# Moving ScalarE's evacuations between the two exp pairs of a group in a bidirectional Mamba block with a feed-forward gate

### What does this kernel compute?

```python
def _mamba(x, win, wconv, bconv, wx, wdt, bdt, Alog, Dp, wout):   # D_INNER 2048, D_STATE 16, SEQ 2048
    xz = x @ win.T
    u, z = jnp.split(xz, 2, axis=-1)
    u = silu(conv1d_causal(u, wconv) + bconv)          # 4 taps
    dbc = u @ wx.T
    dt, Bm, Cm = split(dbc)                            # 64, 16, 16
    delta = softplus(dt @ wdt.T + bdt)
    A = -jnp.exp(Alog)
    dA = jnp.exp(delta[..., None] * A)
    dBu = (delta * u)[..., None] * Bm[:, :, None, :]
    def step(h, t):
        dA_t, dBu_t, C_t = t
        h = dA_t * h + dBu_t
        return (h, jnp.einsum('bdn,bn->bd', h, C_t))
    _, ys = lax.scan(step, h0, (dA, dBu, Cm))
    y = (ys + u * Dp) * jax.nn.silu(z)
    return y @ wout.T

xn = layernorm(x)
s = concat([mamba(xn, forward weights), flip(mamba(flip(xn), backward weights))]) @ wproj.T + bproj
g = silu(relu(xn @ Wq1.T + b1) @ Wq2.T + b2)           # Wq: weights quantised to -1, 0, 1
out = x + s * g
```

### Which lines change?

In a group, ScalarE's other work (evacuations of background products, of u, z, the convolution and dbc, the softplus pair, the correction `fix_b`, and the quantisation passes) stood behind the second pair of exps. It now stands between the first pair and the state copy `h_carry`, which is followed by the second pair. Most of it also moves on by one group: u's copy and the softplus exp to the third group, ln and the dbc copy to the fourth, the silus to the first group of the next step. The background unit is emitted at the head of a group, ahead of `y_acc`, and no longer at its end; in the six steps that make a dbc (the last one aside) it is left out in two of the four groups. The second feed-forward product's columns begin in the first group of a step, output columns pause for two groups, and dbc goes through another PSUM bank.

```diff
@@ wseq (order of the weight loads)
-            wseq += [("u", a) for a in us[:1]]
+            wseq += [("u", a) for a in us]
             if s + 1 < NSTEP:
                 wseq.append(("z", s + 1))
-            wseq += [("u", a) for a in us[1:]]
@@ pe_units()
-                    while gslot[0] != 3:
+                    while gslot[0] != 0 or jnow[0]:
                         yield None
...
                         yield (3, lambda c=c, dm=dm, part=part: out_unit(c, dm, part, st))
+                    if snow[0] <= NSTEP - LEAD:
+                        yield None
+                        yield None
...
-                    yield (1, lambda dm=dm, part=part: half_unit(dm, part))
+                    yield (1 if part else 4, lambda dm=dm, part=part: half_unit(dm, part))
@@ for s in range(NSTEP): for g in range(NG):
+            jnow[0] = jd not in (None, 2 * NCH - 1)
...
                 exp_dA(G, 0)
                 exp_dA(G, 1)
+
+                for f in act_evacs:
+                    f()
+                act_evacs.clear()
+                if g == 0 and s >= 1:
+                    for a in u_of[s - 1][:1]:
+                        u_silu(a)
+                    for a in u_of[s - 1][1:]:
+                        u_silu(a, MB)
+                    z_silu(s)
+                    for f in silu_evacs:
+                        f()
+                    silu_evacs.clear()
+                elif g == 1:
+                    if carried(s + 1):
+                        fix_b(s + 1)
+                elif g == 2:
+                    for a in us:
+                        u_evac(a)
+                    if s + 2 < NSTEP:
+                        delta_exp(s + 2)
+                    if jd == 2 * NCH - 1:
+                        dbc_evac(jd, MU)
+                elif g == 3:
+                    if s + 2 < NSTEP:
+                        delta_ln(s + 2)
+                    if jd not in (None, 2 * NCH - 1):
+                        dbc_evac(jd, MB)
+
+                for _ in range((0, 2 if s > 8 else 1, 1, 1)[g] if s else 0):
+                    f = next(act_it, None)
+                    if f is not None:
+                        f()
                 if G >= 1:
                     h_carry(G - 1)
+                exp_dA(G, 2)
+                exp_dA(G, 3)
+
+                slab_poll()
...
+                if len(us) < 2 and (jd in (None, 2 * NCH - 1) or g in (0, 3)):
+                    background()
+                    if un[0] is not None and un[0] != "end" and un[0][0] == 4:
+                        background()
+                    if un[0] is not None and un[0] != "end" and un[0][0] == 3:
+                        if s > NSTEP - LEAD or g % 2:
+                            background()
+                    elif posts:
+                        posts.pop(0)()
...
                     for a in us[:1]:
                         u_mm(a)
+                    for a in us[1:]:
+                        u_mm(a, MB)
+                    if jd == 2 * NCH - 1:
+                        dbc_mm(jd, MU)
                     if s >= 1:
                         gate(s - 1)
                 elif g == 1:
-                    if jd is not None:
-                        dbc_mm(jd, MC)
-                    for a in us[1:]:
-                        u_mm(a, MB)
+                    if jd not in (None, 2 * NCH - 1):
+                        dbc_mm(jd, MB)
...
-                exp_dA(G, 2)
-                exp_dA(G, 3)
                 scan(G, 1)
-
-                for f in act_evacs:
-                    f()
-                act_evacs.clear()
-                if g == 0:
-                    if s + 2 < NSTEP:
-                        delta_exp(s + 2)
-                    if carried(s + 1):
-                        fix_b(s + 1)
-                elif g == 1:
-                    for a in us:
-                        u_evac(a)
-                    if s + 2 < NSTEP:
-                        delta_ln(s + 2)
-                    if jd is not None:
-                        dbc_evac(jd, MC)
-                elif g == 3:
-                    for a in us[:1]:
-                        u_silu(a)
-                    for a in us[1:]:
-                        u_silu(a, MB)
-                    if s + 1 < NSTEP:
-                        z_silu(s + 1)
-                    for f in silu_evacs:
-                        f()
-                    silu_evacs.clear()
...
-                for _ in range((1, 1, 2 if s > 12 else 1, 0)[g] if s else 0):
-                    f = next(act_it, None)
-                    if f is not None:
-                        f()
-
-                slab_poll()
...
-                if len(us) < 2:
-                    background()
-                    if un[0] is not None and un[0] != "end" and un[0][0] == 3:
-                        if g % 2 or s > NSTEP - LEAD:
-                            background()
-                    elif posts:
-                        posts.pop(0)()
...
```

More of the change, by code:

```diff
@@ L1184, in build_program @@
         gslot = [0]
+        jnow = [False]
         snow = [0]
@@ L1300, in build_program @@
                 exp_dA(G, 1)
+                for f in act_evacs:
[29 more added lines that the diff above has]
+                        f()
                 if G >= 1:
                     h_carry(G - 1)
+                exp_dA(G, 2)
+                exp_dA(G, 3)
+                slab_poll()
+                if drip:
+                    drip.pop(0)()
+                if s in (1, 2) and g == 0:
+                    ln_chunk(s + 1, (MB,))
+                if len(us) < 2 and (jd in (None, 2 * NCH - 1) or g in (0, 3)):
[7 more added lines that the diff above has]
+                        posts.pop(0)()
+                if s == NSTEP - 1 and g == 1:
+                    assert un[0] == "end"
+                    y_load(0, 1, 1, 0, NET - 1)
                 if g == 0:
@@ L1391, in build_program @@
                     q_load(1)
-                for _ in range((1, 1, 2 if s > 12 else 1, 0)[g] if s else 0):
-                    f = next(act_it, None)
-                    if f is not None:
-                        f()
-                slab_poll()
[L1398 to L1401, removed]
-                if len(us) < 2:
-                    background()
-                    if un[0] is not None and un[0] != "end" and un[0][0] == 3:
-                        if g % 2 or s > NSTEP - LEAD:
-                            background()
-                    elif posts:
-                        posts.pop(0)()
-                if s == NSTEP - 1 and g == 1:
-                    assert un[0] == "end"
-                    y_load(0, 1, 1, 0, NET - 1)
         GL = NSTEP * NG - 1
```

### What does the profiler show before the change?

The page is one execution under the profiler, slowest core; times in us unless marked ns, Lnnn a source line. Parts: engine busy times, 40 slices in busy tenths (PEclk is TensorE's granted clock), DMA queues, the critical chain, the costliest instruction groups (busy, mean ns, idle before and its releaser), DMA issues.

```text
span 3584.2 us, 37023 instructions; the slowest of 8 cores (3563.2 to 3584.2 us)
## 1 busy us (share of the span) xinstructions
PE 2355.6 (66%) x8944; PEld 907.7 (25%) x9124; DVE 3108.7 (87%) x1979; ACT 2481.7 (69%) x4080; POOL 2349.6 (66%) x1641
## 2 busy tenths in 40 slices
PE   5446666666655466567667777777677767677765
PEld 2212222222211122222222222222222223232222
DVE  4779878888789898899889998999889998899997
ACT  4567877888777887777767776766766766555662
POOL 2457766766566676677767766676667766666773
PEclk9667988888876778778889998888989988886787
DMA  9467867554453345633234323322223243554423
GB/s 225 120 119 154 160 131 154 118 136 136 123 145 96 108 116 122 169 107 85 69 99 122 96 82 96 106 77 79 78 77 109 89 131 106 153 150 132 136 52 113
DMA packets 329908, 418.79 MB, mean 117 GB/s; under 512 B 76000, under 2 KB 250720, under 8 KB 318432
## 3 DMA queue, kind: packets, MB, share of 16 engines
q1 hardware_dynamic: 301728, 381.11, 37.0%
q0 software_dynamic: 26960, 34.91, 7.3%
q10 hardware_dynamic: 1008, 0.40, 0.0%
HBM read 374.42 MB, written 76.81 MB: 126 GB/s over the span
## 4 chain that ended last, share of the span: by engine, by line
DVE 30%; ACT 25%; PE 22%; issue 17%; POOL 3%; DMA 2%; SPq 0%; ACTq 0%; DVEq 0%; another core or an unknown queue 0%; POOLq 0%
DVE hb L657 16%; ACT ps L609 14%; DVE hb L682 11%; PE ps L373 6%; PE ps L703 6%; PE ps L997 3%; POOL hb L581 2%; ACT L609 2%; PE ps L423 2%; ACT L447 2%; DVE yb L712 2%; PE ps L911 1%; DMA Bsl<-bc_scr 1%; ACT zb L458 1%; PE ps L502 1%
## 5 line engine op out<-in xcount | busy, mean ns | idle before, releaser
L581 POOL TENSOR_TENSOR hb<-du,Bsl 128x1024 bf16<-128x1024 bf16 x1024 | 2156.0, 2121 | 1062.2 <-DVE hb L682 1001.7
L657 DVE TENSOR_TENSOR_SCAN hb<-ps,hb 128x1024 bf16<-128x1024 f32 x1024 | 2318.1, 2280 | 334.4 <-ACT ps L609 192.4
L609 ACT ACTIVATE ps<-delta,A_sb 128x511 f32<-128x511 bf16 x2048 | 1312.2, 676 | 243.3 <-DVE hb L657 241.3
L703 PE MATMUL ps<-hb,ident 128*128 128x512 bf16 x2000 | 660.7, 461 | 1053.4 <-DVE hb L682 1012.5
L682 DVE TENSOR_TENSOR hb<-hb,Csl 128x2048 bf16<-128x2048 bf16 x512 | 622.2, 1215 | 33.7 <-POOL hcar L670 28.9
L703 PEld LDWEIGHTS ps<-hb,ident 128*128 128x128 bf16 x2048 | 188.1, 106 | 1459.5 <-issue 1367.6
L373 PE MATMUL ps<-xn,win 128*128 128x512 bf16 x1874 | 534.5, 433 | 5.6 <-issue 2.6
L911 PE MATMUL ps<-xn,slab 128*128 128x512 bf16 x1004 | 277.3, 423 | 26.0 <-ACT big L920 22.7
L934 PE MATMUL ps<-big,slab 128*128 128x512 bf16 x1002 | 275.8, 421 | 12.6 <-ACT ev L946 11.0
L373 PEld LDWEIGHTS ps<-xn,win 128*128 128x128 bf16 x1920 | 201.5, 110 | 300.0 <-issue 155.2
L673 ACT ACTIVATE hcar<-hb 128x4 f32<-128x4 bf16 x288 | 59.2, 206 | 279.2 <-DVE hb L657 275.3
(11 more groups left out here) (91 smaller groups left out, 1784.1 us busy)
## 6 DMA issues: line engine op xcount, KB each, us to landing
win<-winq SPq DMA_DIRECT2D x176, 256.0 KB, 2.8
arena<-w1t_sl SPq DMA_DIRECT2D x64, 512.0 KB, 6.4
slab<-w1q SPq DMA_DIRECT2D x32, 1024.0 KB, 5.6
arena<-w2t_sl SPq DMA_DIRECT2D x64, 512.0 KB, 5.7
slab<-w2q SPq DMA_DIRECT2D x32, 1024.0 KB, 5.6
slab<-wp_scr SPq DMA_DIRECT2D x24, 1024.0 KB, 6.5
winq<-win SPq DMA_DIRECT2D x64, 256.0 KB, 2.7
Bsl<-bc_scr SPq DMA_DIRECT2D x32, 512.0 KB, 7.2
```

What stands on the lines that cost most here:

```text
L581: e.tensor_mul(out=o, in0=a1, in1=Bsl[:, (q % 5) * 2048 + h_ * 1024: (q % 5) * 2048 + (h_ + 1) * 1024] .rearrange("p (n t) -> p n t", n=2) ...
L609: a=A_sb[:, col:col + 1]: e.activation(out=o, in_=d, func=AF.Exp, scale=a), sA)
L657: scan_v[pi] = b.op("vector", lambda e, h=h, a=a: e.tensor_tensor_scan(out=h, data0=a, data1=h, initial=0.0, op0=ALU.mult, op1=ALU.add), sV)
L703: e.matmul(out=bank(YB), lhsT=ident[:], rhs=r, start=False, stop=sp), sPE if n == GN - 1 else None)
```

### What were the times without the change?

| | |
|---|---|
| time, median of 3 (lowest to highest) | 3587.24 us (3577.44 to 3648.71) |
| profiled execution: its time, its span | 3586.08 us, 3584.2 us |
| TensorE busy | 2355.6 us (66%) |
| VectorE busy | 3108.7 us (87%) |
| ScalarE busy | 2481.7 us (69%) |
| GpSimd busy | 2349.6 us (66%) |
| chain that ended last | DVE 30%, ACT 25%, PE 22%, issue 17% |

### Faster or slower?

Run time went down by 7.5%.

The changed kernel takes 3312 us where the kernel before takes about 3580 us: ratio 0.9252, 95% interval 0.9214 to 0.9289, 268 us less. The forecast was 3482 us, 3425 to 3560. The profiled execution of the changed kernel was a disturbed one (3376 us, TensorE's granted clock 0.80 to 0.82 where undisturbed runs have 0.87), so its waits on TensorE read somewhat high.

The account below looks back on a forecast made before the run. VectorE bounds the steady steps; 259 us of idle time won less 120 us for longer lists gives 139 us, taken as 105 us after GpSimd waits. Predicted 3482 us, range 3425 to 3560.

Parts of the forecast that it names:

- 259 us of VectorE's idle time end on the exps and the state copy: VectorE's idle time before the scans: of 334 us, 192 end on the exps and 67 on ScalarE's state copy.
- The order of TensorE's queue hardly changes: TensorE's queue: its order stays nearly the same, while ScalarE takes each product half a group to a group later.
- These waits nearly vanish: ScalarE's in-order waits at unfinished products (first feed-forward product, silus' table load, dbc copy): 250 us nearly gone.
- No work is added: All engines: the change adds no work, and the table loads stay.
- The new place leaves 3.1 us, so the longer lists stall the scans by 100 to 150 us: ScalarE between the exp pairs: 3.1 us free; third and first groups' lists too long, 100 to 130 us likely, 150 worst.
- Some of it turns into waits on GpSimd: Part of the 139 us gain becomes waits on GpSimd, so the gain is taken as 105 us.

### Why was the prediction right in its direction and too small?

**Main cause.** VectorE, the bounding engine, lost 259 us before the scans because ScalarE, which runs in order, stood at products that TensorE had not finished, and its exps came late (on core 0 such waits cover 246 of the scans' 263 us); in the changed kernel VectorE's waits behind ScalarE are about 43 us (25.8 and 2.7 us before the scans, 14.3 us before the C products). The new order puts more time between each product and its evacuation. Two pairs of runs show that the products' lateness costs the time: in the kernel before, with no list moved, cutting the z product, which the convolution and a background unit wait behind, to a quarter took the time to 0.972 (101 us less); with the silus alone put back into the changed kernel, the scans waited 85 us for the exps, and with the z product also cut, same list and same place, 16 us (times 0.979 and 0.962 of the kernel before; VectorE's product behind the sum over states, the gate, then waited 140 and 170 us). The new places alone are not enough: with all lists there but the background's products half a group closer, the kernel took 1.067 of the time before. The rest of the 268 us is read from the traces.

**"259 us of VectorE's idle time end on the exps and the state copy": right.** This term was the right one, and its causes were the ones named. The prediction listed the waits by ScalarE's time: the first feed-forward product (105 us), the silus (86), dbc (59). By what they made the scans wait on core 0 they are 70, 46 and 50 us; wproj times wout, which it left out, has 32. A wait costs what it makes the bounding engine wait, and that differs from list to list: ScalarE's 76 us at softplus on that core cost 14 us, its 60 us at dbc 50.

**"The order of TensorE's queue hardly changes": wrong for the background.** Its unit stood behind the z product and the convolution at the end of a group, and stands at the head of the group now, ahead of them. With this moved alone, ScalarE's wait at the first feed-forward product went from 105 to 0.9 us, but softplus, whose product now stands behind it, waited 280 us and not 81, and the kernel took 1.014 of the time before.

**"These waits nearly vanish": true of two.** The three fell from 105, 86 and 59 us to 49, 15 and 13.

**"No work is added": right.** VectorE's and ScalarE's busy times moved by under 20 us.

**"The new place leaves 3.1 us, so the longer lists stall the scans by 100 to 150 us": wrong, and the step that failed.** 120 us was taken off the gain for this; about 43 us of waits behind ScalarE are left, and little of that is the lists' length: of the scans' 45 us on core 0, 39 follow a wait at a background product. The window was counted short: between the scan that frees the first pair's banks and the scan that needs the second pair there are two C products, not one. (In the order of the loops one is right for the second group alone.) The timeline of the changed kernel's third group on core 0 shows it (start us, us, engine, line; L656 is the scan, L681 the C product, L608 the exps):

```profile
338.94 1.20 DVE L681 TENSOR_TENSOR hb<-hb,Csl 128x2048 bf16<-128x2048 bf16 x1
339.12 1.30 ACT L608 ACTIVATE ps<-delta,A_sb 128x511 f32<-128x511 bf16 x2 [0.61 <-DVE hb L656]
340.05 4.47 DVE L656 TENSOR_TENSOR_SCAN hb<-ps,hb 128x1024 bf16<-128x1024 f32 x2
...
340.35 0.58 ACT L895 ACTIVATE ev<-ps 128x512 bf16<-128x512 f32 x1
340.83 0.59 ACT L401 ACTIVATE uraw<-ps 128x512 bf16<-128x512 f32 x1
...
343.85 2.51 ACT L608 ACTIVATE ps<-delta,A_sb 128x511 f32<-128x511 bf16 x4
344.43 1.20 DVE L681 TENSOR_TENSOR hb<-hb,Csl 128x2048 bf16<-128x2048 bf16 x1
345.55 2.29 DVE L656 TENSOR_TENSOR_SCAN hb<-ps,hb 128x1024 bf16<-128x1024 f32 x1
```

From the first exps at 339.12 to the scan at 345.55 are 6.4 us; less two pairs of exps of 1.3 us, 3.8 us are free. The list takes 3.4 us (340.42 to 343.85), although its durations add to 4.1 us: neighbours start 0.48 us apart and take 0.58. The scan is not late. The Trainium skill (ScalarE: Activation LUTs, What ACT_TABLE_LOAD costs) says that back-to-back activations overlap by about 93 ns; the trace agrees with 0.10 us.

**"Some of it turns into waits on GpSimd" (34 us off): wrong.** The scans' waits for GpSimd fell, from 55.8 + 17.0 to 47.7 us, and the C products' from 32 to 23 us.

**The sum with measured sizes.** VectorE's waits behind ScalarE fell by 259 - 43 = 216 us and those for GpSimd by 25 + 9 us. One wait that the prediction put at nothing grew by 51 us, from 16 to 67: the gate's. Together 199 us, of the 209 us by which the profiled span fell (3584.2 to 3374.8 us). The other 59 us of the 268 stand in no trace that was kept, so they are not assigned.

**What stays open.** The shares of the softplus, dbc and u lists (14, 50 and 19 us of stalls before) are read from the trace and were not tested one by one. Nor was it tested alone what the roomier window gives, or the smaller edits: dbc's other PSUM bank, the background left out around dbc, and the pauses of the output columns. So dbc's wait (59 to 13 us) may have fallen by these as well as by its new place.

### What carries over to other kernels?

On an engine that runs in order, weigh a wait by what it makes the bounding engine wait, and place an evacuation where its product is surely done. Count the time of a place from a timeline, from the instruction that frees a buffer to the one that needs it, with everything between. Move such lists together and look at what the neighbours then wait for: with one PSUM bank for the background's products, the background moved alone (1.014) or the silus left behind (0.979) came with waits of 140 us or more at the gate, where the whole change has 67.

### What did the runs show of the hardware that was not expected?

Less TensorE work did not make the kernel before faster, but a little slower (1.014, interval 1.002 to 1.027): with the background's products cut to a quarter the granted clock fell from 0.84 to 0.72, the z product's median time rose from 1.89 to 3.3 us, and the wait for the convolution behind it from 86 to 147 us. With the z product cut too, at the same clock of 0.72, the kernel took 0.973: the low clock did not by itself make the kernel slower; what it held up was a product that others waited behind. In this case the cut changed the speed of what was left, so it can be read only with the clock beside it.
